# Rows normalized by ScalarE into two PSUM banks in the quantized stage, and two steps moved forward in the expert stages

## The chip, the cores and the metric

The kernel runs on one core of one Trainium2 chip. A core has five engines that run side by side and meet only at semaphores: TensorE (PE in the profile; PEld is its weight load), VectorE (DVE), ScalarE (ACT), GpSimd (POOL) and SyncE (SP), which issues the DMAs. The time is the device time of one execution in microseconds (us), the median of three runs.

## The reference, cut to what matters

Eight blocks follow one another on 2048 rows `x` of 512 values: four cross attentions and four feed-forward blocks, each `x = x + tanh(gate) * block(layernorm(x))`. The change touches the second to fourth block and the sixth. The fourth, for one, is a mixture of four experts over a dense product, and the sixth is a two-layer product with simulated int8 rounding of rows:

```
def _fake_quant_lastdim(x):
    s = jnp.max(jnp.abs(x), axis=-1, keepdims=True) / QMAX
    s = jnp.maximum(s, 1e-08)
    q = jnp.clip(jnp.round(x / s), -QMAX, QMAX) * s
    return q
def _dyn_quant_linear(x, w, b):
    return jnp.einsum('bti,oi->bto', _fake_quant_lastdim(x), _fake_quant_lastdim(w)) + b
...
h = _layernorm(vit_embeds, gamma, beta)
h = _dyn_quant_linear(h, w1, b1)
h = jax.nn.gelu(h, approximate=False)
h = _dyn_quant_linear(h, w3, b3)
```

The block's input is itself a layernorm of `x`; both norms are folded into one mean and one factor for each row, and then `gamma` and `beta` are applied.

## The kernel before

The rows stay in SBUF for the whole kernel, as 16 tiles of 128 rows (`env.x`, `x_res` in the profile). A stage works through them in pairs: `U` = 8 pairs, `u` is a pair's number. Each engine has a program of its own, written out by hand as a loop over `u`, and the order of the calls in that loop is the order on the engine; a queue is strictly first in, first out, so a step that waits holds all that stands behind it. The profile drops the digits of names: `f_` is the quantized stage (and the last one), `e_` the early stages, `a_` an attention.

**The quantized stage** (`quantized_phase`, 1579 to 1695 us of the profiled execution). In step `u` each engine works on several pairs:
- VectorE: `middle(u-2)` (the row maximum of the hidden rows, L2485, their scale, L2488, and its reciprocal, L2495), `first(u-1)` (the first product out of PSUM, times its scales, L2516), `front(u+1)` (normalizes a pair in four instructions, L2501 and L2506, then the maximum, scale and reciprocal), `scale_diagonals(u-2)` (L2529). `front` reads `x` and `gamma` from SBUF and writes `h` to SBUF.
- ScalarE: `turned(0,u)` (L2438, moves turned rows out of PSUM), `rounding(1,u-2)` (L2431), `second(u-3)` (L2449, the second product out of PSUM), `turned(1,u-2)`, `gelu(u-1)` (L2443), `rounding(0,u+1)` (L2431, waits for the reciprocal `f_inv` that `front(u+1)` ends with).
- TensorE: `turn(0,u)` (L2384), `product(1,u-3)` (L2394 and L2396), `turn(1,u-2)`, `product(0,u)`.
- GpSimd: `bias_first` on pair `u-1` (L2328), then `scale_second` (L2332) and `add` (L2336) on pair `u-3`. Each reads two tiles from SBUF and writes one.

Two PSUM banks, `row_ps` (`f_r` in the profile), turn weight scales into rows at the stage's start. In step 3 (TensorE) and step 4 (VectorE) `start.pe` and `start.dve` use them once more for a small product that the next stage needs. After that they are idle.

**The early stages** (`early_phase`, 1081 to 1320 us) run three blocks at once: "0" on pair `u`, "A" on pair `u-1`, "F" on pair `u-2`, with F's second half on pair `u-3`. `moments` (VectorE) gives mean and variance of a pair, `factor` (GpSimd, L1016 and L1019) turns them into factors, `normalized` (ScalarE, L1231) applies them, TensorE turns the tile (L1105). Products are made in three passes on high and low bfloat16 parts. Two of the low parts matter here: `turned_a_low` (VectorE, L1512), which TensorE's `score` (L1147) waits for, and `dense_low` (GpSimd, L1052), the low parts of the dense weights, made in steps 1 and 2 behind `factor("A", u)`, which TensorE's `dense_part` (L1182) waits for in step 3. Their high parts come from ScalarE at L1373, near the end of the same steps.

Of the kernel before, what the change touches and what calls it, by code (L numbers as in the profile page):

```python
# [841 lines left out]
def early_phase(nc, env, d):  # L842
# [4 lines left out]
    with ExitStack() as ctx:  # L847
# [150 lines left out]
        def _(pool):  # L998
# [37 lines left out]
            for u in range(U + 3):  # L1036
                now, v, p, w_ = u < U, u - 1, u - 2, u - 3
                if 0 <= p < U:
                    factor("F", p)
                if u + 1 < U:  # L1040
                    factor("0", u + 1)
                if 0 <= w_ < U:
                    add_f(2 * w_)
                    add_f(2 * w_ + 1)
                if now:
                    rows_low(2 * u)
                    rows_low(2 * u + 1)
                    factor("A", u)
                if u in (1, 2):
                    for c in (2 * u - 2, 2 * u - 1):  # L1050
                        pool.wait_ge(dense_high, c + 1)
                        nc.gpsimd.tensor_tensor(dense[1][:, c, :], dense_f[:, c, :], dense[0][:, c, :],  # L1052
                                                ALU.subtract).then_inc(dense_low, 1)

# [323 lines left out]
        def _(dve):  # L1378
# [203 lines left out]
            for u in range(U + 3):  # L1582
# [6 lines left out]
                if now:  # L1589
                    route0_front(u)  # L1590
                    route0_back(u)
                if u + 1 < U:
                    moments("0", u + 1)
                if 0 <= v < U:
                    turned_a_low(v)
# [686 lines left out]
def quantized_phase(nc, env, d, quant, start):  # L2282


    with ExitStack() as ctx:
# [24 lines left out]
        diag_ready = sem("diag")  # L2310
# [44 lines left out]
        def _(pe):  # L2355
# [56 lines left out]
            for u in range(1, U + 3):  # L2412
                if u == 3:
                    pe.wait_ge(row_ready, 4)
                    start.pe(pe, row_ps)
                for step, i, v in ((turn, 0, u), (product, 1, u - 3), (turn, 1, u - 2), (product, 0, u)):
                    if 0 <= v < U:
                        for t in (2 * v, 2 * v + 1):
                            step(i, t)

        @block.scalar
        def _(act):
# [29 lines left out]
            for i in range(KC):  # L2452
                weights(i)
            for t in range(2):
                rounding(0, t)
# [6 lines left out]
            for u in range(1, U + 3):  # L2462
# [15 lines left out]
                if u + 1 < U:  # L2478
                    for t in (2 * u + 2, 2 * u + 3):
                        rounding(0, t)  # L2480

        @block.vector
        def _(dve):
# [40 lines left out]

            def scale_diagonals(u):
# [12 lines left out]
            front(1)  # L2538
            dve.wait_ge(row_full, 3)
# [3 lines left out]
            for u in range(1, U + 3):  # L2543
# [4 lines left out]
                if u == 4:  # L2548
                    start.dve(dve, row_ps)
                if u + 1 < U:  # L2550
                    front(u + 1)
# [1025 lines left out]
```

## Time and profile before

| | |
|---|---|
| median of 3 runs | 2565.33 us (2562.86 to 2568.36) |
| profiled execution, its own time | 2563.48 us |
| its span, first to last instruction | 2561.7 us |
| mean granted TensorE clock | 0.954 of full speed |
| TensorE, VectorE, ScalarE, GpSimd busy | 90%, 73%, 51%, 44% of the span |
| early stages | 1081 to 1320 us |
| quantized stage | 1579 to 1695 us |

The busy shares are averages over stages with different limits, and so the two stages have to be looked at by themselves: who waits for whom there, and in what order the instructions of each engine stand in time. A timeline row gives the start, the duration of the merged group, engine, line, operation, tiles and count, and in brackets the idle time before it and what ended it. TensorE's clock has two levels, 1.2 and 2.4 GHz; the granted clock of a stretch is 0.5 where it ran at the lower one throughout and 1 where it ran at the upper one.

### The profile page before, as it was taken

The page shows a single profiled execution, that of the slowest core. Times are in us where ns is not written, and L with a number is a line of the kernel's source. Part 1 is how long each engine was busy: PE and PEld are TensorE (multiplying, and loading weights), DVE is VectorE, ACT ScalarE, POOL GpSimd, SP SyncE. Part 2 cuts the span into 40 slices and gives each one's busy share as a digit, 9 for nine tenths or more (in the row PEclk, how much of TensorE's full clock was granted, in tenths as well). Part 3 has the DMA queues.
Part 4 walks back from the last instruction along what each step waited for, and adds up shares of the span by engine and source line. Part 5 has one row for each costly group of instructions (what it writes and reads, how often), then busy time and mean ns, then how long its engine had stood idle before and what let it go on. Part 6 is the DMA issues. An engine that isn't in the chain of part 4 may idle for free. (4 is left out here: it accounts for less than half of the span.)

```text
span 2561.7 us, 42487 instructions
## 1 busy us (share of the span) xinstructions
PE 2297.3 (90%) x16315; PEld 1262.2 (49%) x16496; DVE 1867.6 (73%) x3042; ACT 1299.2 (51%) x2523; POOL 1115.1 (44%) x914
## 2 busy tenths in 40 slices
PE   5899999999999999778868987668999996999999
PEld 3455555555555555445544544324444443334444
DVE  6667676767676766557757997948888884887765
ACT  5544444444444444335533444546777773556665
POOL 5323232423232321213334443655665653566665
PEclk8999999999999999889978999879999997999999
DMA  5010101010101000010010001010000000310000
GB/s 198 17 42 1 42 2 42 1 42 2 42 1 42 1 34 1 27 59 18 18 59 10 5 5 32 1 40 26 18 26 18 21 10 2 99 58 9 17 17 17
DMA packets 27545, 71.92 MB, mean 28 GB/s; under 512 B 3218, under 2 KB 12050, under 8 KB 25548
## 3 DMA queue, kind: packets, MB, share of 16 engines
q1 hardware_dynamic: 27340, 69.14, 7.8%
q8 instruction: 134, 2.20, 0.4%
q14 instruction: 71, 0.58, 0.1%
HBM read 63.89 MB, written 4.19 MB: 27 GB/s over the span
## 5 line engine op out<-in xcount | busy, mean ns | idle before, releaser
L456 PE MATMUL a_ring<-a_w,a_ot 128*128 128x512 bf16 x1504 | 336.1, 380 | 2.0 <-issue 0.3
L380 PE MATMUL a_ring<-x_high,a_w 128*128 128x512 bf16 x961 | 297.1, 380 | 1.5
L3383 DVE SCALAR_TENSOR_TENSOR f_part<-f_ring,f_s_cols,f_part 128x512 f32<-128x512 f32 x224 | 167.8, 749 | 91.6 <-ACT f_part L3293 87.5
L300 POOL TENSOR_TENSOR a_q_r<-a_q_se,a_minus_half 128x16 f32<-128x16 f32 x32 | 92.8, 2900 | 324.6 <-DVE a_q_se L721 324.6
L3220 PE MATMUL f_ring<-f_xt,f_wgu 128*128 128x512 bf16 x877 | 231.1, 383 | 3.1 <-ACT f_part L3293 0.7
L456 PEld LDWEIGHTS a_ring<-a_w,a_ot 128*128 128x128 bf16 x1536 | 145.8, 98 | 174.1 <-issue 8.3
L3293 ACT ACTIVATE f_part<-f_ring,f_s_cols 128x512 f32<-128x512 f32 x224 | 153.2, 685 | 120.4 <-PE f_ring L3220 120.4
L3157 POOL TENSOR_TENSOR f_part<-f_part 128x512 f32<-128x512 f32 x112 | 159.3, 1423 | 120.4 <-DVE f_part L3383 120.4
L380 PE MATMUL a_ring<-x_low,a_w 128*128 128x512 bf16 x512 | 194.6, 380 | 1.9 <-issue 0.2
L543 ACT ACTIVATE a_sc<-a_sc 128x1024 f32<-128x1024 f32 x32 | 33.8, 1057 | 317.3 <-DVE a_sc L666 317.3
L3233 PE MATMUL f_out<-f_wd,f_h 128*128 128x512 bf16 x657 | 178.7, 380 | 4.4 <-POOL f_h L3162 3.2
L364 PE MATMUL a_ring<-a_w,ctx_high 128*128 128x256 bf16 x1024 | 172.7, 276 | 6.3 <-DVE x_res L727 5.4
L291 POOL TENSOR_TENSOR a_sc<-a_sc,a_rden 128x1024 f32<-128x1024 f32 x32 | 60.8, 1901 | 261.9 <-DVE a_rden L673 261.9
L2664 POOL TENSOR_TENSOR a_qe<-a_qe,a_rqsum 128x1024 f32<-128x1024 f32 x64 | 121.7, 1902 | 121.5 <-DVE a_rqsum L2972 121.5
L380 PEld LDWEIGHTS a_ring<-x_high,a_w 128*128 128x128 bf16 x1024 | 100.4, 98 | 120.2 <-issue 7.4
L684 DVE TENSOR_TENSOR a_q<-a_ring,a_q 128x512 bf16<-128x512 f32 x128 | 88.2, 689 | 86.5 <-ACT a_q L537 85.8
L364 PE MATMUL a_ring<-a_w,ctx_low 128*128 128x256 bf16 x512 | 140.9, 275 | 0.0
L3220 PEld LDWEIGHTS f_ring<-f_xt,f_wgu 128*128 128x128 bf16 x896 | 85.9, 98 | 109.2 <-issue 6.4
L536 ACT ACTIVATE a_q_sq<-a_ring 128x512 f32<-128x512 f32 x128 | 76.5, 598 | 122.1 <-PE a_ring L380 122.1
L2951 DVE TENSOR_REDUCE a_nmax<-a_k 128x2 f32<-128x1024 f32 x64 | 78.3, 1223 | 62.4 <-PE a_k L2711 62.3
L364 PEld LDWEIGHTS a_ring<-a_w,ctx_high 128*128 128x128 bf16 x1024 | 98.6, 99 | 32.8 <-DVE x_res L727 14.7
L688 DVE TENSOR_TENSOR a_q_sq<-a_q_sq 128x512 bf16<-128x512 f32 x128 | 113.3, 885 | 0.0
(390 smaller groups left out, 5485.2 us busy)
## 6 DMA issues: line engine op xcount, KB each, us to landing
staged<-in_w SPq DMA_DIRECT2D x7, 2560.0 KB, 9.1
staged<-in_f_w SPq DMA_DIRECT2D x14, 768.0 KB, 4.2
x_res<-in_x SPq DMA_DIRECT2D x4, 1024.0 KB, 13.5
e_c_f<-in_ctx SPq DMA_DIRECT2D x8, 512.0 KB, 3.8
last_rows_f<-in_ctx SPq DMA_DIRECT2D x16, 256.0 KB, 3.1
last_ct<-in_ctxT SPq DMA_DIRECT2D x16, 256.0 KB, 2.8
out_x<-x_res SPq DMA_DIRECT2D x16, 256.0 KB, 2.0
a_w<-in_ctxT SPq DMA_DIRECT2D x3, 1024.0 KB, 13.0
```

Of the source, the lines that this page charges most:

```text
L300: nc.gpsimd.tensor_tensor(q_r[:], q_se[:], minus_half[:], ALU.pow).then_inc(rq_ready, 1)
L364: last = nc.tensor.matmul(out[:, j * KVCOLS:(j + 1) * KVCOLS], env.ct[a][:, c, t * P:(t + 1) * P], wg[b][:, WKV0 + c * KVCOLS:WKV0 + (c + ...
L380: last = nc.tensor.matmul(out[:], wg[a][:, cols:cols + HD0], env.xt[b][:, c, (k % NS) * W:(k % NS + 1) * W], start=(c == 0 and i == 0), st ...
L456: last = nc.tensor.matmul(out[:], ot[a][:, h, t * P:(t + 1) * P], wg[b][:, WO0 + h * D:WO0 + (h + 1) * D], start=(h == 0 and i == 0), stop ...
L684: nc.vector.tensor_tensor(q[1][:, :, h, :], bank(n, k, QI + h)[:].rearrange("p (b s) -> p b s", s=S), q[0][:, :, h, :], ALU.subtract)\
L688: nc.vector.tensor_tensor(q_sq16[1][:, :, h, :], q_sq[:, h % 2], q_sq16[0][:, :, h, :], ALU.subtract).then_inc(sq_ready, 1)
L2664: nc.gpsimd.tensor_tensor(e, e, rqsum[:, n].unsqueeze(3).broadcast_to([P, 2, H3, HD3]), ALU.mult)\
L3157: nc.gpsimd.tensor_tensor(part[:, s % 2, i, 0, :], part[:, s % 2, i, 0, :], part[:, s % 2, i, 1, :], ALU.add).then_inc(summed, 1)
L3220: last = nc.tensor.matmul(bank(key)[:], wgu[:, c, i, k * P:(k + 1) * P], xt[p][:, n % 2, k, :], start=(p == 0), stop=(p == 1))
L3233: last = nc.tensor.matmul(out_ps[t][:], h[a][:, s % 3, t * P:(t + 1) * P], wd[b][:, c, :], start=(c == 0 and p == 0), stop=(c == C3 - 1 an ...
L3293: nc.scalar.activation(part[:, s % 2, i, k // 2, :], bank(key)[:], ACT.Copy, scale=s_cols[:, c, i, k:k + 1]).then_inc(act_out, 1)
L3383: nc.vector.scalar_tensor_tensor(acc, bank(key)[:], s_cols[:, s % C3, i, k:k + 1], acc, ALU.mult, ALU.add).then_inc(dve_out, 1)
```

## The change

There are three edits.

**Quantized stage.** For pairs 3 to 7, ScalarE now writes `x * rr - mean * rr` into the two banks `row_ps` (`normalized`, an Identity activation with a scale and a bias for each row), and VectorE multiplies by `gamma` in the bank and adds `beta` from there into `h` (`front_normed`, two `tensor_tensor` each in the place of two `scalar_tensor_tensor` each). The bias comes from one new small VectorE instruction (`shift`, 128x16). Pairs 0 to 2 keep `front`. For the banks to be free, `start.pe` and `start.dve` move to step 1.

**Early stages, GpSimd.** In steps 1 and 2 the low parts of the dense weights are made ahead of `factor("A", u)`.

**Early stages, VectorE.** `turned_a_low(v)` stands ahead of `moments("0", u + 1)`.

```diff
@@ early_phase, gpsimd
                 if now:
                     rows_low(2 * u)
                     rows_low(2 * u + 1)
-                    factor("A", u)
                 if u in (1, 2):
                     for c in (2 * u - 2, 2 * u - 1):
                         pool.wait_ge(dense_high, c + 1)
                         nc.gpsimd.tensor_tensor(dense[1][:, c, :], dense_f[:, c, :], dense[0][:, c, :],
                                                 ALU.subtract).then_inc(dense_low, 1)
+                if now:
+                    factor("A", u)
@@ early_phase, vector
                     route0_back(u)
+                if 0 <= v < U:
+                    turned_a_low(v)
                 if u + 1 < U:
                     moments("0", u + 1)
-                if 0 <= v < U:
-                    turned_a_low(v)
                 fill(fill_first.get(u, []))
@@ quantized_phase, tensor
-                if u == 3:
+                if u == 1:
                     pe.wait_ge(row_ready, 4)
                     start.pe(pe, row_ps)
@@ quantized_phase, scalar
+            def normalized(u):
+                act.wait_ge(shift_ready, 1)
+                act.wait_ge(shifted, 2 * u)
+                for k in range(2):
+                    t = 2 * u + k
+                    nc.scalar.activation(row_ps[k][:], env.x[:, t, :], ACT.Identity, scale=rr[:, t:t + 1],
+                                         bias=shift[:, t:t + 1]).then_inc(normed, 1)
...
                 if u + 1 < U:
                     for t in (2 * u + 2, 2 * u + 3):
                         rounding(0, t)
+                if u + 2 < U:
+                    normalized(u + 2)
@@ quantized_phase, vector
+            def front_normed(u):
+                for k in range(2):
+                    dve.wait_ge(normed, 2 * (u - 3) + k + 1)
+                    nc.vector.tensor_tensor(row_ps[k][:], row_ps[k][:], gains[:, 0, :], ALU.mult).then_inc(centred, 1)
+                dve.wait_ge(t_full[0], 2 * u - 2)
+                for k in range(2):
+                    dve.wait_ge(centred, 2 * u + k + 1)
+                    nc.vector.tensor_tensor(h[0][:, u % 2, k, :], row_ps[k][:], gains[:, 1, :], ALU.add)\
+                        .then_inc(shifted, 1)
+                dve.wait_ge(shifted, 2 * u + 2)
+                scales(0, u)
...
             front(1)
+            nc.vector.scalar_tensor_tensor(shift[:], mv[:, :, 0], -1.0, rr[:], ALU.mult, ALU.mult)\
+                .then_inc(shift_ready, 1)
...
-                if u == 4:
+                if u == 1:
                     start.dve(dve, row_ps)
-                if u + 1 < U:
-                    front(u + 1)
+                    front(2)
+                elif u + 1 < U:
+                    front_normed(u + 1)
```

In order, this is what stands on the engines now. VectorE in step 3 of the quantized stage, from `first` to the scale, before (lines of the old file; `staged` holds `gamma` and `beta`):

```order
L2516 SCALAR_TENSOR_TENSOR f_h<-f_o,f_s,f_w_srow 128x512 x2
L2501 SCALAR_TENSOR_TENSOR f_h<-x_res,quant_mv,staged 128x512 x2
L2506 SCALAR_TENSOR_TENSOR f_h<-f_h,quant_rr,staged 128x512 x2
L2485 TENSOR_REDUCE f_am<-f_h 128x2
L2488 TENSOR_SCALAR f_s<-f_am 128x2
```

and now (new line numbers, 12 higher here):

```order
L2528 SCALAR_TENSOR_TENSOR f_h<-f_o,f_s,f_w_srow 128x512 x2
L2540 TENSOR_TENSOR f_r<-f_r,staged 128x512 x2
L2544 TENSOR_TENSOR f_h<-f_r,staged 128x512 x2
L2497 TENSOR_REDUCE f_am<-f_h 128x2
L2500 TENSOR_SCALAR f_s<-f_am 128x2
```

The count of instructions is the same; the four wide ones between `first` and the maximum now take one input from PSUM. ScalarE over the end of one step and the start of the next, before:

```order
L2443 ACTIVATE f_h<-f_h 128x512 x2
L2431 ACTIVATE f_h<-f_h,f_inv 128x512 x2
L2438 ACTIVATE f_qt<-f_t 128x512 x2
L2431 ACTIVATE f_h<-f_h,f_inv 128x512 x2
L2449 ACTIVATE f_o<-f_o,f_s 128x512 x2
```

and now:

```order
L2445 ACTIVATE f_h<-f_h 128x512 x2
L2433 ACTIVATE f_h<-f_h,f_inv 128x512 x2
L2461 ACTIVATE f_r<-x_res,f_shift,quant_rr 128x512 x2
L2440 ACTIVATE f_qt<-f_t 128x512 x2
L2433 ACTIVATE f_h<-f_h,f_inv 128x512 x2
L2451 ACTIVATE f_o<-f_o,f_s 128x512 x2
```

Two instructions are new for each of the five pairs; they stand between `rounding(0, u+1)` and `turned(0, u+1)`. VectorE in a step of the early stages, from the end of stage 0's routing to the key part, before:

```order
L1449 TENSOR_TENSOR e_mid<-e_mid,e_mid_high 128x2x64
L1389 BN_STATS e_stats<-x_res 128x6 x2
L1393 MEMSET e_pace 128x1
L1395 BN_AGGR e_mv<-e_stats 128x2 x2
L1400 TENSOR_SCALAR e_var_eps<-e_mv 128x2
L1401 TENSOR_SCALAR e_neg_mean<-e_mv 128x2
L1512 SCALAR_TENSOR_TENSOR e_xt_a<-e_ring,e_xt_a 128x512 x2
L1541 SCALAR_TENSOR_TENSOR e_w<-e_ring,e_c_vec,e_w 128x512
```

and now (new line numbers, one higher):

```order
L1450 TENSOR_TENSOR e_mid<-e_mid,e_mid_high 128x2x64
L1513 SCALAR_TENSOR_TENSOR e_xt_a<-e_ring,e_xt_a 128x512 x2
L1390 BN_STATS e_stats<-x_res 128x6 x2
L1394 MEMSET e_pace 128x1
L1396 BN_AGGR e_mv<-e_stats 128x2 x2
L1401 TENSOR_SCALAR e_var_eps<-e_mv 128x2
L1402 TENSOR_SCALAR e_neg_mean<-e_mv 128x2
L1542 SCALAR_TENSOR_TENSOR e_w<-e_ring,e_c_vec,e_w 128x512
```

The two low parts passed the six instructions of `moments("0", u + 1)`.

## Rows read from the trace of the kernel before

**Rows 1.** The page: busy time, share of the span and instructions of each engine.

```profile
PE 2297.3 (90%) x16315; PEld 1262.2 (49%) x16496; DVE 1867.6 (73%) x3042; ACT 1299.2 (51%) x2523; POOL 1115.1 (44%) x914
```

**Rows 2.** ScalarE's waits, 1611 to 1663 us: us in total, times, longest.

```profile
ACT f_h L2431 <- DVE f_inv L2495: 12.2, 5, 3.9
ACT f_o L2449 <- PE f_o L2396: 7.4, 7, 1.5
ACT f_qt L2438 <- PE f_t L2384: 1.7, 5, 0.6
```

**Rows 3.** VectorE's timeline, 1639 to 1652 us: start us, duration us, operation, count.

```profile
1639.37 1.41 DVE L2516 SCALAR_TENSOR_TENSOR f_h<-f_o,f_s,f_w_srow 128x512 f32<-128x512 f32 x2
1640.69 3.00 DVE L2501 SCALAR_TENSOR_TENSOR f_h<-x_res,quant_mv,staged 128x512 f32<-128x512 f32 x2
1643.61 2.43 DVE L2506 SCALAR_TENSOR_TENSOR f_h<-f_h,quant_rr,staged 128x512 f32<-128x512 f32 x2
1646.08 1.22 DVE L2485 TENSOR_REDUCE f_am<-f_h 128x2 f32<-128x1024 f32 x1
1647.33 1.09 DVE L2488 TENSOR_SCALAR f_s<-f_am 128x2 f32<-128x2 f32 x1
...
1651.35 1.41 DVE L2516 SCALAR_TENSOR_TENSOR f_h<-f_o,f_s,f_w_srow 128x512 f32<-128x512 f32 x2
```

**Rows 4.** GpSimd's timeline in the same stretch.

```profile
1643.72 3.46 POOL L2332 TENSOR_TENSOR f_o<-f_o,f_w_srow 128x512 f32<-128x512 f32 x2 [0.58 <-ACT f_o L2449]
```

**Rows 5.** VectorE by line and form, 1598 to 1664 us: busy us, mean ns.

```profile
L2501 DVE SCALAR_TENSOR_TENSOR f_h<-x_res,quant_mv,staged 128x512 f32<-128x512 f32 x12 | 17.6, 1503 | 0.0
L2506 DVE SCALAR_TENSOR_TENSOR f_h<-f_h,quant_rr,staged 128x512 f32<-128x512 f32 x12 | 15.6, 1334 | 0.0
...
L2516 DVE SCALAR_TENSOR_TENSOR f_h<-f_o,f_s,f_w_srow 128x512 f32<-128x512 f32 x12 | 8.5, 744 | 0.3 <-issue 0.3
```

**Rows 6.** ScalarE's timeline, from one `rounding(0, u)` to the end of `gelu`.

```profile
1637.56 1.34 ACT L2431 ACTIVATE f_h<-f_h,f_inv 128x512 f32<-128x512 f32 x2 [2.65 <-DVE f_inv L2495]
...
1642.95 0.69 ACT L2449 ACTIVATE f_o<-f_o,f_s 128x512 f32<-128x512 f32 x1 [1.50 <-PE f_o L2396]
1644.78 0.69 ACT L2449 ACTIVATE f_o<-f_o,f_s 128x512 f32<-128x512 f32 x1 [1.14 <-PE f_o L2396]
...
1646.32 1.16 ACT L2443 ACTIVATE f_h<-f_h 128x512 f32<-128x512 f32 x2
```

**Rows 7.** Busy us of each engine in one such step, and the granted clock.

```profile
1640.70:1652.70 12.00, 9.90 (x37) 5.02 (x37) 11.83 (x16) 7.58 (x14) 8.81 (x7) 0.78 0.00 0
```

**Rows 8.** ScalarE's timeline in the early stages, step 4.

```profile
1209.61 1.52 ACT L1231 ACTIVATE e_tiles<-x_res,e_shift,e_rstd 128x512 f32<-128x512 f32 x2 [0.55 <-POOL e_shift L1019]
1212.98 0.31 ACT L1275 ACTIVATE e_sc<-e_sc 128x128 f32<-128x128 f32 x1 [1.85 <-DVE e_sc L1488]
```

**Rows 9.** Steps 3 and 4 of the early stages: length, then busy us by engine.

```profile
1169.50:1195.76 26.26, 21.81 (x176) 13.12 (x178) 21.65 (x66) 12.91 (x26) 9.92 (x12) 0.94 0.04 14
1195.76:1217.72 21.96, 20.02 (x177) 12.71 (x178) 17.55 (x62) 12.80 (x26) 7.46 (x10) 1.00 0.08 25
```

**Rows 10.** TensorE's waits, 1126 to 1190 us (first two) and 1190 to 1275 us.

```profile
PE e_ring L1182 <- POOL e_dense L1052: 3.8, 1, 3.8
PE e_ring L1147 <- DVE e_xt_a L1512: 2.7, 2, 2.0
...
PE e_ring L1147 <- DVE e_xt_a L1512: 3.6, 3, 1.2
```

**Rows 11.** Around the wait for `dense_low`: ScalarE, GpSimd and VectorE timelines.

```profile
1168.12 1.15 ACT L1373 ACTIVATE e_dense<-e_dense_f 128x512 bf16<-128x512 f32 x2
...
1171.89 2.44 POOL L1052 TENSOR_TENSOR e_dense<-e_dense_f,e_dense 128x512 bf16<-128x512 f32 x2
...
1173.43 1.45 DVE L1551 SCALAR_TENSOR_TENSOR e_up<-e_up,e_up_f 99x512 bf16<-99x512 bf16 x1
```

**Rows 12.** VectorE's timeline in step 4 of the early stages.

```profile
1211.02 1.41 DVE L1526 SCALAR_TENSOR_TENSOR x_res<-e_ring,tanh_gates,x_res 128x512 f32<-128x512 f32 x2 [0.64 <-PE e_ring L1134]
```

More of the change, by code:

```diff
@@ L2309, in quantized_phase @@
         t_full, qt_ready, o_full = ([sem(f"{n}{i}") for i in range(2)] for n in ("t_full", "qt", "o_full"))
-        diag_ready = sem("diag")
+        diag_ready, shift_ready, normed = sem("diag"), sem("shift"), sem("normed")
+        shift = sb("shift", [P, NT])
         first_out, biased, gelu_done, second_out, scaled, added = map(sem, (
```

## The prediction, made before the changed kernel ran

> **What bounds the kernel now.** The page comes first: TensorE is busy 90% of the span [rows 1]. That is an average, and it says nothing of the two stretches that the change touches, so I read who waits for whom inside each.
>
> *Quantized stage.* In 1611 to 1663 us, ScalarE waits five times for VectorE's reciprocal `f_inv`, 12.2 us in all [rows 2]. The timelines say why. A step of VectorE is 11.98 us long, from one `first` (1639.37) to the next (1651.35) [rows 3], and VectorE is busy 11.83 us of a 12.00 us step [rows 7]: it is the bound there. ScalarE's own chain, from `rounding(0, u)` at 1637.56 to the end of `gelu` at 1647.48, takes 9.92 us, with 1.50 and 1.14 us of it spent waiting for TensorE's second product [rows 6]. So once VectorE is faster, about 9.9 us is the next limit of a step.
>
> VectorE is that slow because its SBUF instructions stretch. `first`, which reads one tile from PSUM and one from SBUF, has a mean of 744 ns. The normalizing instructions have the same 128x512 form with both tiles in SBUF, and have means of 1503 and 1334 ns [rows 5]; GpSimd works on SBUF tiles in the same time [rows 4].
>
> *Early stages.* A plain step is 21.96 us, with TensorE busy 20.02 of it. Step 3 is 26.26 us [rows 9], and 3.8 us of it is one wait for `dense_low` [rows 10]. In plain steps TensorE waits some 1.2 us for `turned_a_low` (3.6 us in three), and 2.7 us in steps 1 and 2 together, 2.0 of it in step 2 [rows 10].
>
> **The change, part by part.**
>
> *1. VectorE's normalizing from PSUM.* Six pairs in 1598 to 1664 us cost 17.6 + 15.6 = 33.2 us [rows 5]; five of them change, about 27.7 us. No row shows VectorE writing to PSUM. Bounds: 0.74 us each, the row of `first` with its PSUM input, or 1.5 us, the dearest of the present means [rows 5]. I take 0.74: `first` is nearest, and runs beside the same GpSimd work. Then 20 x 0.744 = 14.9 us, so VectorE has 12.8 us less to do. (At 1.5 us it has nothing less.) From the end of a `gelu`, its part of a step would be: maximum, scale and reciprocal of `middle` about 1.6 us, `first` 1.3, four instructions 2.8 (they overlap a little, as the two of `first` do), and again 1.6 for maximum, scale and reciprocal, together 7.3 us. A small `f_s` can still stretch to 1.09 us where its twin would take some 0.2 [rows 3], so 7.3 to 9.1 us. Both lie under 9.9 us, so ScalarE's and TensorE's chain sets the step, and all of ScalarE's wait can go: -12.2 us.
>
> The Trainium skill, SBUF — State Buffer, section "Who interferes with whom", says that a VectorE instruction with two SBUF inputs contends with a GpSimd instruction that reads SBUF, and one with at most one such input outside the two-port modes doesn't. By it the stretch of the four wide instructions goes whole and that of `f_s` may stay; the means of `first` and of the other two agree. Against the change stands Perfetto Trace Analysis, "Optimizing Scalar/DVE Operations": a VectorE access costs about 60 ns on SBUF and 125 ns on PSUM. By that page the 20 instructions would cost 1.3 us more; the 744 ns of a PSUM input hold such a cost already, and VectorE would have that time to spare.
>
> *2. ScalarE's ten new instructions.* The nearest row is `e_tiles`, the same form with scale and bias by row: 1.52 us for two [rows 8]; into PSUM instead of SBUF isn't shown. 5 x 1.52 = 7.6 us. They stand before `turned(0)`, which waits some 0.3 us for TensorE (1.7 us in five) [rows 2], and what they push back further meets the waits for the second product, 7.4 us in that stretch [rows 2]. TensorE's second product does not wait for `turned(0)`. So in the four steps with a `second` nearly all is hidden: 2.6 us of waits in the step shown [rows 6] against 1.5. In the step of pair 3 there is no `second`, and of the four the first has a short wait. I charge 1.3 us. If nothing hides, it is 7.6.
>
> VectorE needs the first bank some 2.9 us after the previous `gelu`, and ScalarE has written it after 1.34 + 0.8 = 2.1 us and the second after 2.9: just in time, no new wait.
>
> *3. `start.pe` and `start.dve` in step 1.* The work is the same, with some 0.8 us on VectorE. In step 4 it stood on the bound, and that step's saving is counted already; in step 1 VectorE is the bound too, and keeps `front(2)` on SBUF. With `shift` (0.15 us) that is up to +1.0. But there, too, the wide instructions run into GpSimd's bias additions, and starting later they meet less of them. I take +0.4, bounds 0 and 1.0.
>
> GpSimd's end of the stage (its last six groups and the next stage's weights) comes behind the last `first`, in the same order; it moves forward as a block.
>
> Sum for the stage: -12.2 + 1.3 + 0.4 = -10.5 us. Bounds: -4 with nothing hidden, and -15 if TensorE, idling less, is granted a higher clock than 0.78 [rows 7], for its second product lies on the 9.9 us chain.
>
> *4. `dense_low` ahead of `factor("A")`.* The high parts come from 1168.12 and end at 1169.27; the low parts start at 1171.89, behind the factor, and end at 1174.33 [rows 11]. Made first, they would end about 1171.1, some 3.2 us earlier, and the factor hardly moves. What is late next is VectorE: `up1_parts` stands in this step alone and is followed by the routing that ScalarE's turned rows wait behind. Its last instruction takes 1.45 us beside the GpSimd work [rows 11]; with that gone about half comes back, but 2.3 us of it remain on VectorE. A plain step of 21.96 plus 2.0 to 2.3 gives 24.1 in place of 26.26 [rows 9]: -2.2, bounds 0 and -4.3.
>
> *5. `turned_a_low` ahead of `moments("0")`.* TensorE's wait goes: 1.2 us in a plain step, 2.0 in step 2, 0.7 in step 1. But little stays in a plain step. `moments("0")` ends 1.3 us later, and so `e_tiles` runs at about 1211.2 to 1212.75 instead of 1209.61, and ScalarE's exponent, at 1212.98 now [rows 8], can start only a quarter of a microsecond earlier. VectorE gains its wait of 0.64 us [rows 12] and loses part of it there. I take -0.4 in each of steps 3 to 6, -1.9 in step 2 (there ScalarE has room) and -0.3 in step 1: -3.8, bounds 0 and -6.3, the waits of rows 10.
>
> Sum for the early stages: -6.0 us.
>
> **Total**: -10.5 - 6.0 = -16.5 us. The profiled execution took 2563.48 us, 1.78 more than its span, and becomes 2547.0. It lies 1.85 under the median of the runs, so the median becomes 2548.8 us.
>
> **The rivals.**
>
> *A. ScalarE becomes the bound.* The new instructions cost their whole 1.52 us a step, as ScalarE waits for TensorE no more. For it: its chain is the next limit. Against: the 7.4 us of waits. The quantized stage gives -12.2 + 7.6 + 0.4 = -4.2, and with the early stages 2555.1 us.
>
> *B. The PSUM instructions are dear.* If reading and writing one bank costs 1.5 us each, VectorE's load is as before and only the early stages gain: 2559.3 us. If those, too, give back half, the time is within 0.2% of before. For it: no row has that form. Against: `first` at 744 ns.
>
> *C. TensorE's clock, slower than before.* In the step of rows 7 TensorE is busy 9.90 us at a granted clock of 0.78, that is 7.7 us' worth of the upper level. If the tighter loop were granted only the lower one (0.5) throughout, a step would need 15.4 us, 3.4 more than now. The point of decision is 7.7 / 12.0 = 0.64. Over five steps +17, less 6.0 for the early stages: 2576 us. Against it: the loop idles less, and the steps with little idle time in the early stages show 1.00 [rows 9].
>
> *D. The early moves change nothing*, as each wait is followed by another: -10.5 alone, 2554.8 us.
>
> **How the numbers follow.** My forecast of 2548.8 us, with its own spread of 2541 to 2556, has 0.60. A has 0.12 and D 0.10; both are faster than before. B has 0.12, of which 0.10 I count as within 0.2% and 0.02 as faster. C has 0.06, slower. So faster 0.84, same 0.10, slower 0.06; 0.2%, or 5 us, is about what a measurement of this kernel can tell from no change. The range of 2540 to 2558 us takes in A, D and the bounds of the hiding, the dear end of B left out, with a little for the spread of the median.
>
> **What would show it.** In the profile after: the pair of `tensor_tensor` groups at 0.7 us each where 3.00 and 2.43 stood; ScalarE's wait for `f_inv` in the stage's middle nearly gone; steps of 9.5 to 10 us between two `first`; `f_r` from ScalarE at about 0.75 us each; the wait for `e_dense` under 1 us and step 3 near 24 us; the wait for `e_xt_a` gone, plain steps at 21.5. I would be wrong if ScalarE's waits for TensorE vanish while a step stays above 11 us (A), if the new groups take over 1.2 us each (B), or if the granted clock between 1605 and 1660 falls below 0.64 (C).

## The result, and the profile after

The changed kernel takes 2538.37 us (median of 4 runs, 2538.19 to 2539.02) beside 2566.72 us (median of 4) for the kernel before. The ratio is 0.9898, with a 95% interval of 0.9886 to 0.9909: 1.0% faster, about 26 us. The two medians lie 28.4 us apart and the two profiled spans 25.3; the four runs of before spread over 5.5 us (2562.86 to 2568.36). The forecast was 2548.8 us, with a range of 2540 to 2558. So the direction was right, but the gain came out more than half as large again as forecast, and the time lies 1.6 us under the range.

The page hardly moves, since it averages over the whole kernel. Its first part, after (the columns are those of [rows 1]):

```profile
PE 2287.5 (90%) x16315; PEld 1258.1 (50%) x16496; DVE 1855.2 (73%) x3043; ACT 1304.5 (51%) x2533; POOL 1109.5 (44%) x914
```

VectorE has 12.4 us less to do than in [rows 1] and the span is 25.3 us shorter (2561.7 to 2536.4). By stage, from the starts of instructions in the two timelines:

| stretch | before, us | after, us | difference | forecast |
|---|---|---|---|---|
| early, steps 1 and 2 | 43.64 | 39.44 | -4.2 | -2.2 |
| early, step 3 | 26.26 | 24.24 | -2.0 | -2.6 |
| early, steps 4 to 6 | 65.87 | 62.90 | -3.0 | -1.2 |
| early, from step 7 to the next stage | 65.20 | 64.27 | -0.9 | 0 |
| quantized stage | 117.7 | 104.3 | -13.4 | -10.5 |

The rest, some 2 us, lies ahead of step 1 (1.1 us) and in stretches that the change doesn't touch. Step 7 is not touched either: there is no pair 8, so no `moments` that the low parts could pass. The 0.9 us from step 7 on are there in `early_warm` too (65.20 to 64.36), which has neither move, and `turned_only`, which has the move, shows 65.04. What makes them was not found.

**The quantized stage.** VectorE's timeline over one step, after (start us, duration us, operation, count; `f_r` are the PSUM banks):

```profile
1621.74 1.41 DVE L2528 SCALAR_TENSOR_TENSOR f_h<-f_o,f_s,f_w_srow 128x512 f32<-128x512 f32 x2
1623.06 1.29 DVE L2540 TENSOR_TENSOR f_r<-f_r,staged 128x512 f32<-128x512 f32 x2
1624.26 1.28 DVE L2544 TENSOR_TENSOR f_h<-f_r,staged 128x512 f32<-128x512 f32 x2
1625.57 1.22 DVE L2497 TENSOR_REDUCE f_am<-f_h 128x2 f32<-128x1024 f32 x1
1626.82 0.73 DVE L2500 TENSOR_SCALAR f_s<-f_am 128x2 f32<-128x2 f32 x1
1627.59 0.17 DVE L2507 RECIPROCAL f_inv<-f_s 128x2 f32<-128x2 f32 x1
1627.67 2.39 DVE L2553 TENSOR_SCALAR f_diag<-ident,f_inv 128x128 f32<-128x128 f32 x2
1629.99 1.21 DVE L2497 TENSOR_REDUCE f_am<-f_h 128x2 f32<-128x1024 f32 x1
```

Where 3.00 and 2.43 us stood in [rows 3], 1.29 and 1.28 stand now. But two small `tensor_scalar`, the diagonals, take 2.39 us. GpSimd at the same time:

```profile
1625.03 2.50 POOL L2334 TENSOR_TENSOR f_o<-f_o,f_w_srow 128x512 f32<-128x512 f32 x2
1627.48 2.50 POOL L2338 TENSOR_TENSOR x_res<-x_res,f_o 128x512 f32<-128x512 f32 x2
```

The diagonals are issued 0.19 us after GpSimd's addition has begun and end 0.08 us after it. GpSimd's pair of L2334, the one of [rows 4], fell from 3.46 to 2.50 us. The two kernels' VectorE lines over the same five steps, from `rounding(0,2)` to `rounding(0,7)` (busy us, mean ns | idle before), before:

```profile
L2501 DVE SCALAR_TENSOR_TENSOR f_h<-x_res,quant_mv,staged 128x512 f32<-128x512 f32 x10 | 14.5, 1490 | 0.0
L2506 DVE SCALAR_TENSOR_TENSOR f_h<-f_h,quant_rr,staged 128x512 f32<-128x512 f32 x10 | 14.2, 1453 | 0.0
L2488 DVE TENSOR_SCALAR f_s<-f_am 128x2 f32<-128x2 f32 x10 | 5.3, 533 | 0.3
L2529 DVE TENSOR_SCALAR f_diag<-ident,f_inv 128x128 f32<-128x128 f32 x9 | 3.1, 378 | 0.0
```

and after:

```profile
L2540 DVE TENSOR_TENSOR f_r<-f_r,staged 128x512 f32<-128x512 f32 x10 | 6.4, 688 | 0.0
L2544 DVE TENSOR_TENSOR f_h<-f_r,staged 128x512 f32<-128x512 f32 x10 | 6.4, 680 | 0.0
L2500 DVE TENSOR_SCALAR f_s<-f_am 128x2 f32<-128x2 f32 x10 | 3.4, 341 | 0.3
L2553 DVE TENSOR_SCALAR f_diag<-ident,f_inv 128x128 f32<-128x128 f32 x9 | 8.8, 1009 | 0.0
```

So the wide instructions lose 15.9 us, `f_s` 1.9, and the moved `start.dve` 0.9 (two lines of 0.7 and 0.2); the diagonals add 5.7. That is -13.0 us of VectorE's work. The stretch itself went from 57.26 to 44.39 us, -12.9: VectorE's work is what the steps follow, before and after. Each engine's busy time in that step, and the granted clock (us, then PE, PEld, DVE, ACT, POOL busy, PEclk, DMA share, GB/s):

```profile
1612.00:1621.70 9.70, 8.14 (x41) 4.45 (x41) 9.53 (x15) 9.07 (x16) 7.44 (x6) 1.00 0.00 0
1621.70:1631.50 9.80, 7.34 (x33) 4.45 (x32) 9.63 (x15) 8.22 (x15) 7.42 (x6) 0.83 0.00 0
1631.50:1641.30 9.80, 8.56 (x41) 4.57 (x41) 9.63 (x16) 7.15 (x12) 7.41 (x6) 1.00 0.01 3
```

VectorE is busy 9.63 of 9.80 us, and waits for no other engine from 1621.7 to 1641.3 us. The granted clock is 1.00 in two of these three steps. But the 0.78 of [rows 7] was a low one among the steps of before (stretches of 12 us from 1615 to 1663 us show 0.96, 0.90, 0.81 and 0.91). Over the whole five-step stretch the clock rose only from 0.85 to 0.88, since it was 0.63 in the 8 us from 1595 to 1603. ScalarE's two largest waits, 1598 to 1642 us:

```profile
ACT f_h L2433 <- DVE f_inv L2507: 3.5, 4, 1.4
ACT f_o L2451 <- PE f_o L2398: 1.0, 1, 1.0
```

The wait for `f_inv` is still the largest (3.5 of the 12.2 us in [rows 2]); the wait for the second product is down from 7.4 to 1.0. ScalarE's timeline shows the new work at the forecast price, 1.47 us for two, into PSUM:

```profile
1629.03 1.47 ACT L2461 ACTIVATE f_r<-x_res,f_shift,quant_rr 128x512 f32<-128x512 f32 x2
```

**The early stages.** TensorE's timeline in steps 2 and 3, after, and the same rows of before. After:

```profile
1154.99 1.07 PE L1148 MATMUL e_ring<-e_w,e_xt_a 128*64 128x64 bf16 x48 [0.26 <-DVE e_xt_a L1513]
1157.28 1.09 PE L1106 MATMUL e_ring<-ident,e_tilesF 128*128 128x128 f32 x8
...
1166.16 2.76 PE L1183 MATMUL e_ring<-e_dense,e_xt_f 128*128 128x512 bf16 x12 [0.91 <-POOL e_dense L1051]
```

Before:

```profile
1158.15 1.41 PE L1147 MATMUL e_ring<-e_w,e_xt_a 128*64 128x64 bf16 x48 [2.00 <-DVE e_xt_a L1512]
...
1161.64 1.97 PE L1105 MATMUL e_ring<-ident,e_tilesF 128*128 128x128 f32 x8
...
1174.39 4.38 PE L1182 MATMUL e_ring<-e_dense,e_xt_f 128*128 128x512 bf16 x12 [3.85 <-POOL e_dense L1052]
```

The waits went as forecast: 2.00 us to 0.26, and 3.85 to 0.91. What the forecast had not priced is the duration of the work behind them. The same eight turns of `e_tilesF` took 1.97 us before and 1.09 after, the same twelve products 4.38 and 2.76. Before, the granted clock was 1.00 in step 2 up to the `score` at 1158.15 us, 0.70 from there to the end of step 2, 0.85 over the whole of step 2, and 0.94 over step 3 [rows 9]:

```profile
1146.18:1169.50 23.32, 17.38 (x148) 11.13 (x150) 16.55 (x55) 12.27 (x24) 7.21 (x10) 0.85 0.10 29
```

and after it was 0.96 and 1.00:

```profile
1145.23:1164.21 18.98, 15.81 (x148) 10.38 (x150) 15.91 (x53) 12.20 (x24) 6.04 (x10) 0.96 0.02 8
1164.21:1188.45 24.24, 20.98 (x177) 12.39 (x179) 20.46 (x67) 12.73 (x26) 9.44 (x12) 1.00 0.07 22
```

### The profile page after: what moved, and what is told of

Its sections match the earlier page's. It is cut to its first block and busy times, and to the rows that moved or that the text cites. A ratio compares the mean times of both kernels' runs of the same rounds, so it can differ in the third digit from the quotient of the medians.

```text
span 2536.4 us, 42508 instructions
## 1 busy us (share of the span) xinstructions
PE 2287.5 (90%) x16315; PEld 1258.1 (50%) x16496; DVE 1855.2 (73%) x3043; ACT 1304.5 (51%) x2533; POOL 1109.5 (44%) x914
## 6 DMA issues: line engine op xcount, KB each, us to landing
a_w<-in_ctxT SPq DMA_DIRECT2D x3, 1024.0 KB, 12.9
```

## The experiments

Four questions: which edit brought how much; whether VectorE's gain is that of the PSUM operand; whether the diagonals now set the step; and what the clock's part is, in either stage. Each kernel is compared with the kernel before as it ran beside it, at 2563.69, 2563.91 or 2563.49 us.

### Which edit brought what

`quant_only` is the changed kernel with both early moves undone; `early_only` the kernel before with both of them. `dense_only` and `turned_only` have one of them:

```diff
# dense_only
-                    factor("A", u)
                 if u in (1, 2):
                     ...
+                if now:
+                    factor("A", u)
# turned_only
+                if 0 <= v < U:
+                    turned_a_low(v)
                 if u + 1 < U:
                     moments("0", u + 1)
-                if 0 <= v < U:
-                    turned_a_low(v)
```

> Only the edit of the quantized stage; the early stages stand as before. In the changed kernel that stage got 13.4 us shorter (from its first VectorE instruction to the next stage's first maximum) and the early stages some 10.4 us. If the parts are independent, this kernel is 13 to 14 us faster than before. If part of the stage's gain came from how the early stages left the engines, it is under 12.

> Only the two moves in the early stages. Independent parts: 10 to 12 us faster than before. My sum on record (6.0 us) would show as 5 to 7 us, the rest of the changed kernel's gain then being noise or an effect of both edits together.

> Only the dense low parts ahead of the factor. On record: 2.2 us (0 to 4.3) faster. In the changed kernel step 3 took 24.24 us instead of 26.26, so 2.0 us. If TensorE's clock after the former wait of 3.8 us gives back more, up to 4.

> Only the low parts of the turned rows ahead of the moments. On record: 3.8 us. Theory now: plain steps give 1.0 us each (4 of them) and steps 1 and 2 give 4.2 us, since with the wait of 2.0 us gone TensorE keeps the upper clock level; together 8 to 9 us. Rival: the 4.2 us of steps 1 and 2 need the other move too; then this kernel is 4 to 6 us faster.

| kernel | median, us | ratio to before, 95% interval | gain, us |
|---|---|---|---|
| quant_only | 2549.28 | 0.9938 (0.9922 to 0.9955) | 14.4 |
| early_only | 2553.23 | 0.9959 (0.9947 to 0.9971) | 10.5 |
| dense_only | 2560.14 | 0.9986 (0.9976 to 0.9995) | 3.5 |
| turned_only | 2556.61 | 0.9970 (0.9959 to 0.9981) | 7.1 |

The quantized stage and the early stages are independent: 14.4 + 10.5 = 24.9 us, and in the traces `quant_only`'s stage is 104.4 us long, as in the changed kernel. The two early edits only seem to be. Their medians add up, 3.5 + 7.1 = 10.6, but in the traces the early stages, from step 0 to the next stage, gain 0.8 us with `dense_only`, 6.5 with `turned_only` and 10.0 with both. `dense_only`'s trace has another 2.9 us in the attention stage behind them, which no edit touches; why is not known.

`turned_only` gained less than the 8 to 9 us expected. It shortens steps 1 and 2 from 43.64 to 39.09 us, so all of the 4.2 us found there belongs to this edit, and a plain step to 20.98. Its step 3 is 27.31 us, 1.05 longer than before, with the wait for `e_dense` still at the 3.8 us of [rows 10]: the granted clock over it is 0.88 in the place of 0.94, and the first twelve dense products take 5.30 us, not 4.38. `dense_only` gains 1.3 us in step 3, and nothing in step 2, where both waits remain. So each edit takes away one wait and leaves the other's, and a part of what it gains at the higher clock is lost again at the wait that is left. Over steps 1 to 3 the edits gain 3.5 and 1.1 us apart, and 6.2 together.

### Is it the PSUM operand?

`norm_sbuf` is the changed kernel, but ScalarE writes the normalized rows to two SBUF tiles, and VectorE works on those. Instructions, order and counts are the same.

```diff
+        normed_rows = [sb(f"n{b}", [P, D]) for b in range(2)]
...
-                    nc.scalar.activation(row_ps[k][:], env.x[:, t, :], ACT.Identity, ...
+                    nc.scalar.activation(normed_rows[k][:], env.x[:, t, :], ACT.Identity, ...
-                    nc.vector.tensor_tensor(row_ps[k][:], row_ps[k][:], gains[:, 0, :], ALU.mult)
+                    nc.vector.tensor_tensor(normed_rows[k][:], normed_rows[k][:], gains[:, 0, :], ALU.mult)
```

(and the addition of `beta` likewise).

> The changed kernel, but ScalarE writes the normalized rows into two SBUF tiles instead of two PSUM banks, and VectorE multiplies and adds from there: same instructions, same order. Theory (VectorE's instructions with two SBUF inputs wait for GpSimd's): the four wide VectorE instructions of a pair take 4 to 6.5 us again instead of 2.6, the steps of the quantized stage 11.5 to 12.5 us instead of 9.8, and the kernel is 8 to 11 us slower than the changed one. Rival (the gain is that ScalarE took over part of VectorE's arithmetic): step and time as in the changed kernel, within 2 us.

It took 2551.64 us (0.9947 of before, 0.993 to 0.9964), 13.3 more than the changed kernel's 2538.37; 8 to 11 were expected. The stage itself is 117.60 us long in this trace, against 117.72 before and 104.28 with the change: all of its gain is gone. (The trace has a further 3 us behind the stage that no edit accounts for, and so this kernel is a little faster than the 10.5 us of the early edits would make it.) VectorE's timeline, the step that answers to the one above:

```profile
1631.83 3.00 DVE L2541 TENSOR_TENSOR f_n<-f_n,staged 128x512 f32<-128x512 f32 x2
1634.75 2.37 DVE L2545 TENSOR_TENSOR f_h<-f_n,staged 128x512 f32<-128x512 f32 x2
1637.15 1.22 DVE L2498 TENSOR_REDUCE f_am<-f_h 128x2 f32<-128x1024 f32 x1
1638.41 1.09 DVE L2501 TENSOR_SCALAR f_s<-f_am 128x2 f32<-128x2 f32 x1
1639.54 0.17 DVE L2508 RECIPROCAL f_inv<-f_s 128x2 f32<-128x2 f32 x1
1639.62 1.36 DVE L2554 TENSOR_SCALAR f_diag<-ident,f_inv 128x128 f32<-128x128 f32 x2
```

3.00 and 2.37 us are about the durations of [rows 3] (3.00 and 2.43), and the distance between two `first` is back at 12 us (1630.51 to 1642.42 here). So the gain does not come from ScalarE having taken over a part of the normalizing: it comes from where VectorE's operand lies (for the multiplication its result moves too; for the addition the operand alone). With both inputs in SBUF an instruction of this form costs 1.5 to 1.6 us beside GpSimd (means in this stage of `norm_sbuf`), with one in PSUM 0.69. This agrees with the rule that the prediction took from the Trainium skill.

### Do the diagonals set the step?

`diag_act` takes the diagonals from VectorE and gives them to ScalarE, behind `second`:

```diff
-                if 2 <= u < U + 2:
-                    dve.wait_ge(inv_done[1], u - 1)
-                    scale_diagonals(u - 2)
...
+                if 2 <= u < U + 2:
+                    for t in (2 * u - 4, 2 * u - 3):
+                        nc.scalar.activation(diag[t % 2][:], env.ident[:], ACT.Copy,
+                                             scale=inv[1][:, t % 2:t % 2 + 1]).then_inc(diag_ready, 1)
```

> The changed kernel with the scaled diagonals made by ScalarE (two Copy activations with a scale, behind the second product's move) instead of VectorE. In the changed kernel VectorE's pair of diagonals takes 2.39 us in place of 0.46, ending with GpSimd's addition, and VectorE is busy 9.63 of a step's 9.8 us. Theory: VectorE is still the bound by that wait; without it a step takes 8.5 to 9.0 us (ScalarE's sum with the new work, about 8.7) and the kernel is 3 to 5 us faster than the changed one. Rival: ScalarE and TensorE's chain holds the step at 9.8 us anyway: no change, or 1 to 3 us slower for the added work.

It took 2535.90 us (0.9888 of before, 0.9871 to 0.9904). The steps between two `first` are 8.66 to 8.70 us, 1.1 less than the 9.78 of the changed kernel. Now ScalarE has no idle time (busy 8.67 of 8.70 us), while VectorE waits for `gelu`. ScalarE's timeline, the busy times of a step, and VectorE's largest wait over 1604 to 1650 us:

```profile
1616.31 0.68 ACT L2484 ACTIVATE f_diag<-ident,f_inv 128x128 f32<-128x128 f32 x2
```

```profile
1620.90:1629.60 8.70, 7.33 (x38) 3.98 (x37) 8.00 (x14) 8.67 (x17) 7.46 (x6) 1.00 0.00 0
```

```profile
DVE f_am L2501 <- ACT f_h L2445: 8.7, 5, 5.4
```

(The longest, 5.4 us, stands behind the last front; the four others, 3.2 us, are in the steps.)

So in the changed kernel's steps VectorE was the bound, through the diagonals, and ScalarE's own limit lies near 8.7 us with the diagonals, 8.0 without their 0.68. The stage is 102.1 us long in this trace, 2.2 less than with the change. Is this a better kernel? 3 to 5 us were expected of it. Both were run again beside each other.

> The changed kernel itself, beside the next one on the same chip: 26 to 28 us faster than before.

> The changed kernel with the scaled diagonals on ScalarE, once more, beside the changed kernel. Its first profile showed steps of 8.7 us instead of 9.8 between two first, but 1.8 us of this were lost between the last first and the stage's end: 2 to 3 us faster than the changed kernel. If the two chips of the earlier runs made that difference, none.

The changed kernel took 2535.74 us (0.9889, 0.9872 to 0.9905), the one with ScalarE's diagonals 2536.13 us (0.9895, 0.9879 to 0.9912). Their traces show the stage's gain again (105.4 and 102.1 us), but it doesn't show in the time: with four runs each, an interval reaches 4 us to either side, and 2 us can't be told from none. So these runs give no reason to prefer this version.

### What the clock gives

In `warm` and `start_only` the quantized stage of the kernel before has its small product in step 1; `warm` has besides twelve products that nothing uses, in steps 3 to 6, in banks that are idle there:

```diff
-                if u == 3:
+                if u == 1:
                     start.pe(pe, row_ps)
...
+                if 3 <= u <= 6:
+                    for c in range(12):
+                        nc.tensor.matmul(row_ps[c % 2][:], w_t[:, 0, c % KC, 0:P],
+                                         w_t[:, 1, c % KC, :], start=True, stop=True)
```

> The kernel before with the small product moved to step 1, and in steps 3 to 6 of the quantized stage 12 extra matmuls behind product(0,u), into the two free banks, whose results nobody reads: TensorE idles less while VectorE stays the bound. Theory: the granted clock rises to about 1.0 in these steps, the steps stay at 12 us (VectorE), and the interval after them, which TensorE sets, falls from 9.7 to some 7.2 to 8 us: 1 to 2.5 us faster than before in all. Rival: that interval fell in the changed kernel for another reason than the clock; it stays at 9.7 us.

> The kernel before with only the small product moved from steps 3 and 4 to step 1. On record for the changed kernel: +0.4 us (0 to 1.0). Here VectorE is the bound in step 1 and in step 4, so the work moves from one to the other: within 0.5 us of before.

`start_only` took 2564.59 us (1.0003, 0.9993 to 1.0012), no difference. `warm` took 2563.34 us (0.9998, 0.9989 to 1.0008), no difference either, where 1 to 2.5 us were expected. The clock did rise, and the steps stayed at 12 us:

```profile
1639.00:1651.00 12.00, 9.79 (x49) 5.12 (x48) 11.83 (x15) 6.93 (x13) 9.10 (x7) 1.00 0.00 1
```

VectorE is busy 11.83 of 12.00 us at a granted clock of 1.00, as it is at 0.78 in [rows 7]. So a faster TensorE alone is worth nothing in this stage of the kernel before, and the clock is no rival to VectorE as the cause of the stage's -13 us.

`warm` shows something else that the prediction needed: what the other chain costs at the upper clock. ScalarE's timeline, the two ends of the stretch that [rows 6] gave for before:

```profile
1635.85 1.34 ACT L2435 ACTIVATE f_h<-f_h,f_inv 128x512 f32<-128x512 f32 x2 [2.54 <-DVE f_inv L2499]
...
1642.91 1.16 ACT L2447 ACTIVATE f_h<-f_h 128x512 f32<-128x512 f32 x2
```

From `rounding(0, u)` to the end of `gelu` are 8.22 us here, at a granted clock of 1.00, and were 9.92 in [rows 6], at 0.83. The trace of before shows both in itself: 8.22 us from 1613.11 at 1.00, and 9.65 to 9.92 us in the three steps behind it, at 0.82 to 0.83. On the last step, where VectorE has no front left to make, `warm` gives no answer: the clock fell again behind the added work (0.89 over 1663 to 1673 us) and that step stayed at 9.68 us.

In the early stages TensorE is busy most of the time (20.02 of 21.96 us in a plain step, [rows 9]), and there the test came out the other way. `early_warm` is the kernel before with 17 unused products in the two places where TensorE waited: nine ahead of `mid`'s turn in step 2, and eight ahead of the `score` behind it.

```diff
+            def busy(bank_, n):
+                for c in range(n):
+                    nc.tensor.matmul(bank_[:], g_t[0][:, c % KC, 0:P], g_t[0][:, (c + 1) % KC, :],
+                                     start=True, stop=True)
             def turn_mid(kind, u, ready, source):
+                if kind == "m0" and u == 2:
+                    wait_bank(pe, kind, u)
+                    busy(bank(kind, u), 9)
...
                 wait_bank(pe, "sA", u)
+                if u == 1:
+                    busy(bank("sA", u), 8)
```

> The kernel before with 17 extra matmuls in step 2 of the early stages, whose results are overwritten: 9 ahead of TensorE's wait for stage 0's routed rows (2.36 us idle before) and 8 ahead of its wait for the low parts of the turned rows (2.00 us idle). VectorE's work and order stay. Theory (in the changed kernel steps 1 and 2 gained 4.2 us although TensorE's waits there were only 2.7, since with less idle time the clock stays at the upper level): here the waits stay where they end, but the groups behind them run at the upper level (the eight transposes of e_tilesF 1.1 us, not 1.97), and the time from the turn of step 1 to that of step 3 falls by 1 to 2 us. Rival (the gain is VectorE's shorter chain alone): the clock may rise but that time stays within 0.3 us.

It took 2559.74 us (0.9984, 0.9974 to 0.9993), 3.75 less than the kernel before, with more work in it; 1 to 2 us were expected. TensorE's timeline in step 2:

```profile
1152.18 2.11 PE L1111 MATMUL e_ring<-e_g_t 128*128 128x512 bf16 x9
...
1154.98 1.89 PE L1111 MATMUL e_ring<-e_g_t 128*128 128x512 bf16 x8
1157.05 1.17 PE L1156 MATMUL e_ring<-e_w,e_xt_a 128*64 128x64 bf16 x48 [0.18 <-DVE e_xt_a L1521]
...
1159.43 1.09 PE L1105 MATMUL e_ring<-ident,e_tilesF 128*128 128x128 f32 x8
```

`score` still starts 11.9 us after the step's first turn (1145.17), as before (1158.15 less 1146.18, 12.0): the data is no earlier. But the eight turns of `e_tilesF` take 1.09 us in the place of 1.97, the clock over the step is 1.00 and was 0.85, and the step is 20.43 us long in the place of 23.32, that is -2.9. Step 1 (20.31) and step 3 (26.27) are as before. This trace is 4.5 us shorter in all; of the rest, 1.0 lies ahead of step 1, as in the changed kernel, and 0.8 behind the turn of step 7. Neither is explained by the added products. So of the 4.3 us by which the change shortens step 2 (23.32 to 18.98), the time up to `score` holds 2.2 us (11.97 to 9.76: less waiting), and what follows holds 2.1 us (11.35 to 9.22), at a granted clock of 0.70 before and 1.00 after. `early_warm` has 8.55 us there, also at 1.00: the clock is enough for all of the 2.1 us, and 0.7 us of new waits take a part of it back in the changed kernel (0.27 and 0.38 for `e_probs` and `e_xt_f` from VectorE).

One pair of traces has to be read with care here. In `warm`, whose early stages are those of before, with the same waits, the eight turns took 1.09 us and step 2 21.69, but step 3 27.48, with its first twelve dense products at 5.30 us: the fall of the clock came later and cost about the same. The sum of steps 1 to 3 is steady, 69.48 to 70.01 us in the four traces with unchanged early stages. By it the change gains 6.2 us (63.68), and `early_warm` 2.5 to 3.0 (67.01).

## Why the prediction was right in its sign and too small

Nearly all parts of the sum went the way that was forecast, and three of them were too small. The main working figure of the quantized stage, a step of 9.9 us, was met by luck.

**Right, by its own steps.** The PSUM instructions cost 0.68 and 0.69 us; 0.744 was taken from [rows 5], and `norm_sbuf` shows that the reason was right too: the operand's place. ScalarE's new work costs 1.47 us for two, against 1.52 [rows 8], and hides. The stage's opening, up to `rounding(0,2)`, went from 24.61 to 24.77 us, +0.16 against +0.4 with bounds of 0 and 1.0. Step 3 with its next limit "24.1 in place of 26.26" is 24.24, but only with both edits; `dense_only`, which this term was for, has 24.94. The other edges of the rivals: no step lies at or above 11 us (A), no new wide group at 1.2 us each (B), and no lasting granted clock under 0.64 (C; the lowest of the three shown is 0.83, and 0.63 stood for 8 us ahead of them, with a mean of 0.88), and `early_only` rules out D.

**Failed: "ScalarE's and TensorE's chain sets the step", at 9.9 us.** The steps came out at 9.8 us, and the agreement is an accident. VectorE's part was put at 7.3 to 9.1 us. It measures 7.54 from the first maximum to the last reciprocal (1.52 + 6.02), near the lower end; but the sum left out the diagonals, which stand behind that part, outside the path that was followed from `gelu`. At their old 0.5 to 1.4 us they would have fitted. Now VectorE reaches them just after GpSimd has begun its addition, and they wait for its end: 2.39 us. The 9.9 us of the other chain was too high in its turn. It was read from a step whose stretch had a granted clock of 0.83; at 1.00 the same chain, without the new work, takes 8.22 us, in `warm` and in the trace of before itself. The prediction knew this only as a bound of -15 us for the stage, and kept 9.9 in its sum. In the changed kernel, with the new work in it, it takes 8.34 us from 1618.01 at 1.00, and 9.50 us from 1627.79, where the clock is 0.82; only there does it come near VectorE's step (ScalarE still waits 0.28 us for VectorE). With the new work and the diagonals on ScalarE, `diag_act` shows steps of 8.7 us. Had these kept their old price on VectorE, a step would have been 8.0 to 8.9 us (7.54 + 0.48 or + 1.36), an estimate that no run shows; where the clock is at 0.82, the other chain with its 9.50 us would then be the longer one.

**Failed: the term of -10.9 us for five steps; it measures -12.9.** It was made from ScalarE's waits (-12.2, and +1.3 for the new work), as though the other chain would bind in each step. Only VectorE's own lines give it: -15.9 - 1.9 - 0.9 + 5.7 = -13.0. The prediction had its saving on the wide instructions at 12.8 us, from the mean over all twelve; the five pairs concerned were dearer (28.7 us for 20, where 27.7 had been taken), and the new ones cheaper (12.8 where 14.9 had been taken). In the first of these steps GpSimd has no additions yet, the diagonals take 0.46 us, and the step is 8.17 us between two `first`, with VectorE waiting 0.8 us for `gelu`; in the second `f_s` takes 0.17 us, and it is 9.18. The end of the stage gained a further 0.7 us (35.85 to 35.12).

**Failed: the price of a wait in step 2, -1.9 us; it measures -4.3.** The wait was counted at its length. The prediction used the granted clock as a bound of the quantized stage and as a rival that could cost time; in the early stages, where TensorE is busy most of the time, it was in no term. About half of the step's gain is work at the higher clock, by `early_warm`. Step 1 (-0.3 forecast) gained nothing, +0.1.

**Failed: the plain step, -0.4 us; it measures -1.0.** The mechanism was right, the size wrong. The row of ScalarE that follows those of [rows 8], before:

```profile
1215.48 0.38 ACT L1295 ACTIVATE e_pt<-e_ring 128x256 bf16<-128x256 f32 x1 [0.18 <-PE e_ring L1113]
```

and the three rows after:

```profile
1203.44 1.52 ACT L1232 ACTIVATE e_tiles<-x_res,e_shift,e_rstd 128x512 f32<-128x512 f32 x2 [1.71 <-POOL e_shift L1019]
1204.89 0.31 ACT L1276 ACTIVATE e_sc<-e_sc 128x128 f32<-128x128 f32 x1
...
1207.10 0.38 ACT L1296 ACTIVATE e_pt<-e_ring 128x256 bf16<-128x256 f32 x1
```

As forecast, `e_tiles` is later and the exponent stands right behind it. Counted from the end of `e_mid` on VectorE (1206.76 and 1199.41), `e_tiles` started after 2.85 us before and 4.03 now, 1.2 later; the forecast had 1.6. The exponent comes 6.22 and 5.48 us after it, -0.74 against -0.25 forecast, since VectorE's wait of 0.64 us [rows 12] goes whole and not in part. `e_pt` follows 8.72 and 7.69 us after it: -1.03, the step's gain. The other 0.3 us, between the exponent and `e_pt`, were in no term, and what they are was not found.

**The range.** Its low end of 2540 us allowed for 25 us in all. The early stages brought 10.1 us where 6.0 were forecast, and the quantized stage 13.4 where 10.5 were. The two misses differ in kind. In the early stages TensorE's clock was left out of the price of a wait, a plain step's gain was under-sized, and 0.9 us at the end have no known cause. In the quantized stage, by `warm`, the clock alone gains nothing; there the wrong limit was put under the sum.

## What to carry to other kernels

Where VectorE bounds a step and GpSimd works on SBUF beside it, look at the mean duration of one form with its operands in SBUF and in PSUM: an idle bank can be worth more than an instruction saved. Then add up all that stands on the engine in one step, not the path from one event to the next; a short instruction that the path doesn't hold can land behind GpSimd's work and wait it out. A limit that goes through TensorE is worth reading in more than one step, with the granted clock beside it (8.22 and 9.92 us here for the same chain). A wait of TensorE on the path is worth its length and, if the clock fell behind it, also the difference of the durations of the same work before and after it; read both in the rows. Where a second wait stands close behind, as in `turned_only`, the clock can fall there instead.

## What the runs showed of the hardware that was not expected

- Two `tensor_scalar` of 128x128 in SBUF took 0.48 us where GpSimd was idle, 1.36 us when issued 1.4 us after GpSimd's pair had begun (`norm_sbuf`: 1639.62 and 1638.22), and 2.39 us when issued 0.19 us after it. The Trainium skill, SBUF — State Buffer, section "Who interferes with whom", says that a `tensor_scalar` can enter a mode that needs the port pair shared with GpSimd, that whoever issues first holds it for the whole instruction, and that the other is blocked. The rows agree, one instruction at a time: each of the two small ones waits for the end of one GpSimd instruction. With the change, GpSimd's two end at 1628.76 and 1629.98; the diagonals run from 1627.67 for 1.17 us, to 1628.84, and from 1628.76 for 1.31, to 1630.07. In `norm_sbuf`, where the first has only the pair's second instruction to wait for (its end is at 1640.69), it takes 1.16 us, to 1640.78, and the second takes 0.28, as where GpSimd is idle.
- GpSimd gains by the change too: its instructions have means of 1275 to 1282 ns in these steps, and had 1428 to 1649 before.
- VectorE multiplying in place in a PSUM bank (688 ns for 128x512) costs no more than PSUM to SBUF (680 ns), and ScalarE's activation from SBUF into PSUM (770 ns mean) about what it costs into SBUF (802 ns in `norm_sbuf`).
- Unused products in two waits made a kernel faster (`early_warm`, -3.75 us, of which 2.9 lie in the step that holds them), and in the other stage changed nothing (`warm`), as another engine was the bound there.
- The same products can run at the lower clock in one execution and at the upper in another, with the same waits: eight turns 1.97 us before and 1.09 in `warm`, and then twelve dense products 4.38 and 5.30 us.
